# The feed-forward product cut into two halves of 268 columns

### Which function is being tuned?

```python
x = x + attn_a(layernorm(x), ...)
x = x + ffn(layernorm(x), W_base, b_base, A_w, B_w, router_w, cores)
x = x + attn_b(layernorm(x), ...)
x = x + ffn(layernorm(x), W_base, b_base, A_w, B_w, router_w, cores)

def ffn(x, W_base, b_base, A_w, B_w, router_w, cores):
    result = einsum('bsd,od->bso', x, W_base) + b_base        # 512 -> 512
    ax = einsum('bsd,rd->bsr', x, A_w)                        # 512 -> 16
    probs = softmax(einsum('bsd,ed->bse', x, router_w))       # 512 -> 8
    mixed = einsum('bseq,bse->bsq', einsum('bsr,erq->bseq', ax, cores), probs)
    return result + einsum('bsr,or->bso', mixed, B_w) * 2.0
```

### What was edited?

The weights of the feed-forward layer are placed with the 24 small columns first, and the 536 columns are cut into two halves of 268. The first half (step `F24`) holds the small columns and wide columns 0 to 243; VectorE adds these 244 columns to x in the router's step. The second half (step `F`) holds wide columns 244 to 511 and fills 268 columns of its bank. LoRA becomes two matmuls: 268 columns onto the second half, and the 244 others into the rest of that bank. The last residual becomes two additions of VectorE. The orders of all five engines are written anew; they hold the same steps. The mask products of the attention are as before.

```diff
+FFN_HALF = (HID + FFN_SMALL) // 2
+FFN_LEFT = FFN_HALF - FFN_SMALL
...
 ORDER = {
     "tensor": spelled("tensor",
...
                 elif kind == "F24":
...
-                    product(step, (fT_hi, fT_lo), tile_columns(n), (wf_hi, wf_lo), HID, FFN_SMALL, ("fT", n))
+                    product(step, (fT_hi, fT_lo), tile_columns(n), (wf_hi, wf_lo), 0, FFN_HALF, ("fT", n))
...
                 elif kind == "F":
                     n = at[0]
-                    product(step, (fT_hi, fT_lo), tile_columns(n), (wf_hi, wf_lo), 0, HID, ("fT", n), closes=False)
+                    product(step, (fT_hi, fT_lo), tile_columns(n), (wf_hi, wf_lo), FFN_HALF, FFN_HALF, ("fT", n), closes=False)
                 elif kind == "L":
                     n = at[0]
                     wait_read(("uT", n))
-                    close_unit(nc.tensor.matmul(bank(("F", n)), uT[:, n % 2, :], lora_sb[:], start=False, stop=True), ("F", n))
+                    nc.tensor.matmul(bank(("F", n))[:, 0:FFN_HALF], uT[:, n % 2, :], lora_sb[:, FFN_LEFT:HID], start=False, stop=True)
+                    close_unit(nc.tensor.matmul(bank(("F", n))[:, FFN_HALF:BANK], uT[:, n % 2, :], lora_sb[:, 0:FFN_LEFT],
+                                                start=True, stop=True), ("F", n))
...
+            def residual_turned(n):
+                unit = ("F", n)
+                wait_drained(dve, work_drained, ("F24", n))
+                wait_filled(dve, work_filled, unit)
+                left, right = rows_of(n)[:, 0:FFN_LEFT], rows_of(n)[:, FFN_LEFT:HID]
+                nc.vector.tensor_tensor(left, bank(unit)[:, FFN_HALF:BANK], left, ALU.add)
+                drained(nc.vector.tensor_tensor(right, bank(unit)[:, 0:FFN_HALF], right, ALU.add), unit)

             def router(n):
                 unit = ("F24", n)
                 wait_filled(dve, work_filled, unit)
-                drained(nc.vector.tensor_copy(f24[:, n % 2, :], bank(unit)[:, 0:FFN_SMALL]), unit)
-                wait_drained(dve, work_drained, unit)
+                wait_mark(mark(nc.vector.tensor_copy(f24[:, n % 2, :], bank(unit)[:, 0:FFN_SMALL])))
                 nc.vector.tensor_reduce(negmx[:], f24[:, n % 2, RANK:FFN_SMALL], AX_X, ALU.max,
                                         negate=True).then_inc(negmx_ready, 1)
+                left = rows_of(n)[:, 0:FFN_LEFT]
+                dve.wait_ge(bias_added[1], n + 1)
+                drained(nc.vector.tensor_tensor(left, bank(unit)[:, FFN_SMALL:FFN_HALF], left, ALU.add), unit)
...
                 elif kind == "L":
-                    residual(("F", *at), 1)
+                    residual_turned(*at)
...
-        "wf": np.concatenate([arr(L0_ffn_W_base), arr(L0_ffn_A_w), arr(L0_ffn_router_w)]).T,
+        "wf": np.concatenate([arr(L0_ffn_A_w), arr(L0_ffn_router_w), arr(L0_ffn_W_base)]).T,
```

More of the change, by code:

```diff
@@ L231 @@
     "tensor": spelled("tensor",
[L232 to L235, removed]
+        "ccddddgwhhhghhihhhgicjjjdhjhjjhcdghjjhhkihdgjjhkhhjjjhijhjgmmjjhhkknnjjjhohomkihjhjhjhjhjjhjdjjjhhkgjjmkihhjjh"
+        "jjhjhkkhjjjhnjnjoojhjjgkkihjjhjhrkjhjjhmjjjsjjhhjjmkknjjjhjjnoojrukkisvJurjjjvjjJjjjmkkjjjsjjCjjjCnkkDmdnoouvJ"
+        "DrGdsCgvuGJDhghhChdhiDhGdhgjGhjjhhjjhijjjhhkhjhjjjhjgkihjjhjhkkjhjjmjhjjhjjhjjhjkkimjjjnnjjkkjjjojjjojjjkkjjjr"
+        "jjjjkkmmnnoosvurJsvuJ"),
     "vector": spelled("vector",
-        "abaIbIccIIddeafedfdhehhahfhbbhhhecdhhfehcdhhhehfldfhhhhhlhmmhlnnhhemfohhhhhhdhhlpmehhhhqfhhhnnlophhhhrqhhlshmm"
-        "hhnnrltstompqJABJArBsCCltnmDEnFDoEpdeqfJrFAsdtBefCJAhBhhDEChFhdeDhEfFhdehhhfhhhhhhhlhhlhmhhhhmlnnopqmlrmnstnop"
-        "qrstJJ"),
+        "ababIIccIIddeafedfdehhhebhhfhhhabcdhhehfcdhhhlfehfdhhhhhlmmehhlnnhhomhhhhhhfdhhlepmhhhhhfhhnnloqhphhhqrhhmlshh"
+        "mnthnorpqstJrlAJBABsmCCltnmnDEopdeqFJABrDEfstFCdefJAhBhhDEChFdhehDEfFhdehhhhfhhhhhlhhhlhmhhhhmlnnopqrlmmnnopsq"
+        "trJstJ"),
     "scalar": spelled("scalar",
-        "bcIIbcIIffgfgibbgciIjwfjjjjcgjjjiffIgjjijjjjjgjIIjnnjjjfijjjjjjjjjgjijjjjjfjjjjjnInIqjjjgjjijjjrjjjjjqjjjjIjjj"
-        "jjjjrnnIsijjsujjjujjjqrjjBBsjjjjjjCCnDdnFDGuFqfrdsgBfGuCDgBCFdiDfGFdgGjjifjjIjIgjjjjjjjijjjjjjjjjjjjjjijjjjjjn"
-        "njjjjjjjjjqjjjjrjjjnsnuqrsu"),
+        "IbIbccIIffgfgifwbgcijjIbjjcjgfIijfjjgjjjjijjgjjjnnjjIjifjjjjjjjjjjgjiIjjjfjjjjjnjnjjjjgqijIjjjrqjjjjIjjjjjjnsj"
+        "jIjjnIjjuriqsjujrjjjjjjBBjjjsjjjCjjnCDdnuFqfrDGBdFsCgufGDgBCFdiDfGFdgGjjjjjifjjjjjjjgjijjjjjjjjjjjIIjjjijjnjjj"
+        "jjnjjjjjjjqjjjjjrjjnnsqursu"),
     "gpsimd": spelled("gpsimd",
-        "aaddddaaeeddIdIeeIdpIIpIIIqqpAqADDdpdAqADdDdIIppqq"),
+        "aadddadaeedddIIIeedppIqqIIIIpAAqDdpqADdADdDdIIpqpq"),
     "sync": spelled("sync",
-        "HHiiiiHHHiiHHHiiHHJJJJiiiiJJ"),
+        "HiiHiiHHiiHiHHHHHiJJiiiiJJJJ"),
 }
@@ L1135, in normalise, with residual @@
                                                 inverse.unsqueeze(3).to_broadcast([P, QPG, GH, HD]), ALU.mult), unit)
-            def residual(unit, norm):
+            def residual(unit):
                 n = unit[1]
                 wait_filled(dve, work_filled, unit)
-                if own_tile(n) and norm == 0:
+                if own_tile(n):
                     dve.wait_ge(own_copied[n - NT], 16 * SHARE)
                 else:
-                    dve.wait_ge(bias_added[norm], n + 1)
+                    dve.wait_ge(bias_added[0], n + 1)
                 drained(nc.vector.tensor_tensor(rows_of(n), bank(unit), rows_of(n), ALU.add), unit)
+            def residual_turned(n):
[5 more added lines that the diff above has]
+                drained(nc.vector.tensor_tensor(right, bank(unit)[:, 0:FFN_HALF], right, ALU.add), unit)
             def router(n):
@@ L1217, in _ @@
                 elif kind == "O":
-                    residual(("O", at[0]), 0)
+                    residual(("O", at[0]))
                 elif kind == "st2":
```

### What did one profiled run look like?

How to read it: one execution, slowest core, us unless ns; L and a number is a source line. 1 busy time by engine, 2 the same in 40 slices (tenths; PEclk the granted TensorE clock), 3 DMA queues, 4 the chain that set the end, 5 groups by cost and what they waited for, 6 DMA issues and landing times.

```text
span 234.5 us, 3991 instructions; the slowest of 8 cores (230.9 to 234.5 us)
## 1 busy us (share of the span) xinstructions
PE 219.9 (94%) x1362; PEld 155.4 (66%) x1362; DVE 158.5 (68%) x470; ACT 141.5 (60%) x299; POOL 72.5 (31%) x88
## 2 busy tenths in 40 slices
PE   7559989999999999999999999999999999999983
PEld 5359777874666755567577568887785664756861
DVE  1176994998979899689455606565979998334531
ACT  2550579578775486967926394446569856775130
POOL 3732492349230250510372511333340700000040
PEclk9967999999999999999999999999999999999999
DMA  5986200000510001220022100000000000000002
GB/s 102 310 214 170 90 5 4 3 1 1 191 67 4 0 11 60 67 68 4 0 98 85 46 0 3 0 22 0 27 1 3 3 1 0 4 0 1 0 3 89
DMA packets 7252, 10.32 MB, mean 44 GB/s; under 512 B 2144, under 2 KB 3760, under 8 KB 7232
## 3 DMA queue, kind: packets, MB, share of 16 engines
q1 hardware_dynamic: 7232, 10.06, 14.6%
HBM read 8.91 MB, written 0.52 MB: 40 GB/s over the span
## 4 chain that ended last, share of the span: by engine, by line
PE 77%; DVE 10%; DMA 6%; ACT 3%; SPq 2%; issue 1%; POOL 1%; ACTq 0%
PE scores L894 11%; PE ctx_ps L913 10%; PE work L810 10%; PE work L812 10%; PE work L816 9%; PE work L793 9%; PE work L863 9%; PE scores L899 4%; DMA x_sb<-in_x 3%; DVE rowmax L1110 3%; PE work L995 2%; DMA stage<-in_wf 2%; DVE work L1106 2%; ACT xn L615 1%; DVE stats L1029 1%
## 5 line engine op out<-in xcount | busy, mean ns | idle before, releaser
L685 ACT ACTIVATE probs<-scores 128x512 f32<-128x512 f32 (+1 forms) x128 | 65.9, 572 | 25.1 <-PE scores L894 14.4
L894 PE MATMUL scores<-QT,KT 128*128 128x512 f32 (+1 forms) x128 | 46.4, 427 | 0.2 <-ACT probs L685 0.2
L863 PE MATMUL work<-KT,QT 128*128 128x384 f32 (+11 forms) x144 | 43.0, 383 | 0.9 <-ACT KT L664 0.7
L1106 DVE CUSTOM_DVE_ANT_0 work<-work,seen_sb 128x288 f32<-128x288 f32 (+7 forms) x64 | 34.9, 605 | 4.2 <-PE work L863 3.8
L863 PEld LDWEIGHTS work<-KT,QT 128*128 128x128 f32 x144 | 25.1, 191 | 9.0 <-issue 2.2
L913 PE MATMUL ctx_ps<-probs,V 128*32 128x512 f32 (+1 forms) x256 | 29.9, 574 | 0.0
L542 POOL TENSOR_TENSOR rot<-qk,sin_sb 128x160 f32<-128x160 f32 (+1 forms) x24 | 13.9, 598 | 46.1 <-DVE qk L1052 32.7
L894 PEld LDWEIGHTS scores<-QT,KT 128*128 128x128 f32 x128 | 23.4, 190 | 5.6 <-ACT probs L685 2.4
L523 POOL TENSOR_TENSOR rstd<-veps,neghalf 128x1 f32<-128x1 f32 x14 | 8.5, 605 | 60.2 <-DVE veps L1031 60.2
L810 PE MATMUL work<-w_hi,xT_hi 128*128 128x384 f32 (+1 forms) x64 | 21.2, 347 | 0.3 <-ACT xT_hi L621 0.2
L1110 DVE TENSOR_REDUCE rowmax<-work 128x2 f32<-128x128 f32 (+7 forms) x48 | 19.9, 463 | 1.3 <-PE work L872 0.9
(11 more groups left out here) (116 smaller groups left out, 442.5 us busy)
## 6 DMA issues: line engine op xcount, KB each, us to landing
stage<-in_w SPq DMA_DIRECT2D x6, 384.0 KB, 3.1
stage<-in_wd SPq DMA_DIRECT2D x4, 512.0 KB, 6.7
stage<-in_wf SPq DMA_DIRECT2D x2, 536.0 KB, 5.3
x_sb<-in_x SPq DMA_DIRECT2D x4, 256.0 KB, 6.3
probs<-in_w SPq DMA_DIRECT2D x2, 384.0 KB, 7.1
x_own<-x_sb SPq DMA_DIRECT2D x4, 128.0 KB, 2.5
out_x<-x_own SPq DMA_DIRECT2D x2, 256.0 KB, 2.1
b_sb<-in_b SPq DMA_DIRECT2D x1, 384.0 KB, 8.4
```

Of the source, the lines that this page charges most:

```text
L685: nc.scalar.activation(probs[:, s % RING, lo:hi], scores[:, s % SCORE_BANKS, lo:hi], ACT.Exp).then_inc(exp_done, 1)
L863: ins = nc.tensor.matmul(bank(unit)[:, 0:len(gs) * keys], QT[:, n % QRING, q, j * P:(j + 1) * P], KT[:, layer, gs[0]:gs[-1] + 1, 0:keys], ...
L894: ins = nc.tensor.matmul(scores[:, s % SCORE_BANKS, lo:hi], KT[:, layer, g, i * P:(i + 1) * P], QT[:, n % QRING, g // 2, lo:hi], start=Tru ...
L1106: drained(nc.vector.tensor_tensor_reduce(bank(unit)[:, 0:keys], bank(unit)[:, 0:keys], seen[:, BANK - keys:BANK], 1.0, MASKED, ALU.add, AL ...
```

### How fast was the old version?

| what | value |
|---|---|
| time, median of 3 runs | 237.05 us (236.91 to 237.28) |
| time of the profiled execution | 236.28 us |
| its span, slowest core | 234.5 us (all cores 230.9 to 234.5) |
| TensorE busy | 219.9 us |
| VectorE busy | 158.5 us |
| ScalarE busy | 141.5 us |
| GpSimd busy | 72.5 us |
| mean granted clock of TensorE, all cores | 0.985 to 0.993 |

### What was predicted before the run?

TensorE, busy 94% of the span, was taken to bound the kernel. 7.1 us saved on the product, minus 0.3 for LoRA, 0.9 for VectorE and 0.7 for waits, leaves 5.2 us: 231.8 us, range 229.6 to 234.9 us.

### What happened to the run time?

Change in run time: -3.4%.

The changed kernel takes 228.19 us (median of 4 runs, 227.48 to 230.02) against 236.98 us before (4 runs). The ratio is 0.9662 with a 95% interval of 0.963 to 0.9693, which is 8.0 us of 237.0 us. The profiled execution took 227.69 us, with a span of 225.9 us on the slowest core and 223.4 to 225.9 us on all eight.

The account below looks back on a forecast made before the run.

Parts of the forecast that it names:

- the product's mechanism: Feed-forward product: a matmul's price follows its columns at 256 to 512, but 24-column matmuls still start only every 0.11 us.
- a term for the product: Feed-forward matmuls on TensorE: 1.2 us less per token tile, 7.1 us less over six tiles.
- the forecast 5.2 us: Whole kernel: net gain, 7.1 us saved minus 0.3 for LoRA, 0.9 for VectorE on the path and 0.7 for waits.
- The product's price: Feed-forward layer, per token tile: 24 matmuls of 268 columns at 0.12 us take 2.89 us, instead of 4.08 us.
- LoRA in two parts: LoRA's passes split into 268 and 244 columns: about 0.05 us more per tile on 0.86 us.
- 0.7 us for waits: Router's chain: less product between its small columns and transposed mixture hides less of it, taking 0.7 us back.
- VectorE's additions: Router's extra addition and two-piece residual: about 0.42 us per half, 0.56 us more per tile, about 0.15 us after the last product.
- The feared end: Second layer: new order leaves VectorE-bound row maxima later or thinner, TensorE's gain becomes waits; about 238.5 us, slower given 0.09.
- VectorE's 3.4 us: VectorE's added work over all tiles from the extra addition and split residual, 0.56 us per tile; most expected where VectorE has room.

### Why was the prediction right in the product and wrong in the sum?

The forecast was 231.8 us (229.6 to 234.9); measured were 228.19 us. The direction and the product's mechanism held, the size did not: 8.0 us were gained where 5.2 us were forecast.

**The main cause, and the step that failed.** The prediction's sum had a term for the product and none for the new orders; they appeared in it only as a risk. With the old product in the new orders the kernel took 0.9899 of the time before (0.9865 to 0.9933), 2.4 us less. The change from there to the full one, the product alone, is worth 5.6 us, near the forecast 5.2 us. The missing term is the order's 2.4 us (1.6 to 3.2). This split holds with the orders changed first. With the product changed first, in the old orders, the kernel became 1.2 us slower, and the orders then bring 9.2 us: so the product's 5.6 us were there only because the orders came with it.

**The product's price.** That a tile's 24 matmuls would take 2.89 us instead of 4.08 us held: four matmuls of 268 columns took 0.49 us, so 24 take 24 × 0.1225 = 2.94 us, and 1.14 us are saved per tile. Before, a matmul of 24 columns started every 0.11 us, nearly as slowly as one of 256 columns (0.118 us). The Trainium skill, "TensorE: Matmul & The Clock Gate", section "LDWEIGHTS (loading the stationary operand)", gives a weight load as its columns divided by 1.2 in ns; 128 columns are 107 ns by that, an estimate from the page, and the measured 0.11 us agrees. LoRA in two parts was expected to cost 0.05 us more; it took 0.86 us, as before.

**How much of it reaches the end.** The prediction counted six tiles alike and took off 0.7 us for waits. In the new orders, one profiled execution with the old product against one with the new, the stretch from the first matmul of the attention's row maxima to tile 3's attention residual (tiles 0 and 1, and the first half of tile 2) became 2.3 us shorter, the stretch from there to tile 3's feed-forward residual (the rest of tile 2, and tile 3) 2.2 us. Together these are 4.5 us, all that TensorE saved on four tiles (4 × 1.14 = 4.56 us); up to tile 1's attention residual, ahead of every feed-forward product, the two executions differ by 0.2 us. In the second layer, from tile 5's attention residual to the end, the two tiles brought 1.1 us together, half of what TensorE saved on them: it now waits for the mixture, 0.36 us for tile 4 and 0.29 us for tile 5, where it had no such wait with the old product. For the last tile the chain runs from the first half through copy, exponential, reciprocal and mixture, and the second half is hidden behind it. So what the forecast took off evenly over six tiles was lost in the second layer alone; that 5.2 us comes near the measured 5.6 us (4.5 to 6.7) is in part luck.

**VectorE's additions.** They were put at 0.42 us each and measured at 0.40 to 0.43 us; the new one fell into the wait for the router's exponential, as expected (219.51 us, with the exponential at 219.63 us). The feared end, in which the second layer's row maxima eat the gain, did not come: from tile 3's feed-forward residual to tile 5's attention residual the kernel took 57.2 us before and 57.7 us after. The 238.5 us forecast for that end are not the sum of its terms either: 237.0 us with the gain gone and VectorE's 3.4 us added make 240.4 us.

**What the prediction did not see at all: the product's gain depends on the order.** In the old order, with the fewest steps moved that let it run, the same product gave 1.0052 of the time before (1.0018 to 1.0087). Up to tile 3's attention residual it saved 1.9 us (120.4 us from the first row maxima, against 122.3 us before). Then the stretch to tile 3's feed-forward residual grew from 12.95 us to 15.70 us. One part of that is shown: the router's new addition waited 2.18 us for a bias that GpSimd added late, TensorE stood behind it, and its granted clock went to 0.50, which is 1.2 GHz. The Trainium skill says in "TensorE: Matmul & The Clock Gate", section "What's actually happening", that the array's default is the throttled clock and that activity releases it; the trace agrees, with 0.50 granted right after a stretch in which TensorE was busy for 2.91 us of 5. With that one GpSimd step moved ahead (both kernels with the changed first steps of ScalarE and VectorE) the kernel became about 1.6 us faster (ratio 1.003 to 0.9961), and the stretch 13.77 us instead of 15.65 us. A second part is a wait of the kind for which the prediction took 0.7 us off, but not on the router's chain: in the old order the wide half of tile 4's product hides the way from tile 5's attention residual to its normalised rows. With the old product and with the new that way is 3.6 us long; the new product in it is 1.3 us shorter, and TensorE's wait there grew from 0.73 us to 2.06 us. No run moved a step to cure that wait. The rest of what the old order loses with the new product (0.9961 against 0.9662, all told) was not taken apart step by step, and stays open.

**What in the order brings 2.4 us.** One part is the start: the first eight steps of ScalarE and ten of VectorE alone gave 0.9972 of the time before (0.9947 to 0.9998), about 0.7 us less, with 1.2 us at the first row maxima. The rest of these 1.2 us was gone in that execution, in which ScalarE waited 3.0 us for the feed-forward weights. With those weights rounded later as well it was 0.9954 (0.9924 to 0.9984), which is not clearly better. The other part lies between the first row maxima and tile 3's feed-forward residual, which took 135.2 us before and 134.3 us with the new order and the old product. Which of its steps do that was not tried.

### What carries over to other kernels?

Here a matmul with 128 columns of weights of its own cost 0.11 us with 24 columns and 0.12 us with 268. Where a trace shows that, fill the narrow matmuls up with columns from a wide product; the saving can be read off the start-to-start intervals. How much of it reaches the end hangs on what the shortened product was hiding: with the new orders all of it came through in four tiles, and half in the last two. A change that moves an addition into an earlier step gives that step a new input, so the producer's place in its own engine's order has to be moved with it. When a change brings a new order along, it is a second change: look for the first place where the new order does something else, and give it a term of its own in the sum.

### What had not been expected of the hardware

Where TensorE was idle at the start decided which work the lower clock fell on. Before, it was idle for 4.74 us right ahead of its first products, and the matmuls of 384 columns in its first products started every 0.32 us until about 20 us, and every 0.17 us from there on. With the order changed, the idle time (3.17 us) came ahead of the first transposes and of matmuls that only keep it busy, the granted clock was 0.78 between 10 and 15 us, and the first product already ran at 0.17 us per matmul. With the first steps of ScalarE and VectorE alone changed, the granted clock from 15 to 20 us was 0.97 to 1.00 on all eight cores, against 0.51 to 0.88 before.
